# One gather tile in 48 fetched by SyncE row by row, with the loop unrolled by four periods

### What does this kernel compute?

```python
h = maximum(layernorm(x), 0)                  # 6250 nodes x 256
z2 = concatenate([h[src], h[dst]], axis=1)    # 106250 edges, sorted by dst
e = z2 @ W1 + b1
deg = seg(ones)                               # seg: sum over the edges of a node
mean_agg = seg(e) / maximum(deg, 1)
w = eig[:, 0];  s = seg(abs(w)) + 1e-8;  wn = w / s[dst]
dir_av = seg(e * abs(wn))
dir_dx = abs(seg(e * wn) - h)
out = concatenate([h, mean_agg, dir_av, dir_dx], axis=1) @ W2 + b2
out = relu(batchnorm(out * snorm_n) * gamma + beta)
result = x + h + out
```

### What was edited?

The second tile of the fourth group of every even period from period 2 on (17 tiles) is no longer gathered by GpSimd. SyncE loads the tile's 128 indices into `hand_idx`, reads them 16 at a time into registers, and issues for each index one DMA of one row of `h_rows` into one partition of a buffer of its own: 64 rows in each period, two buffers that take turns, issued two periods ahead. TensorE waits for those rows besides the slot's other tiles and takes that tile from the buffer. All engines' loops now hold four periods instead of two. The core of the diff (`...` marks hunks that are left out: semaphores and signatures):

```diff
--- before.py
+++ after.py
@@ -28,6 +28,8 @@
 PLANES = SUMS * PARTS
 GEN_SEGS = 4
 EARLY = 10
+HAND_Q, HAND_T = 3, 1
+HAND_REGS = 16
 REL, DST, ABS_W, W_ = 0, 1, 2, 3
 NORM_EPS = 1e-5
 SUM_EPS = 1e-8
@@ -135,6 +137,8 @@
         early_b = flat[:, 0:16 * (D + 1)].rearrange("p (t n) -> p t n", n=D + 1)
         early_tiles = EARLY * TILES
         assert early_tiles == RING * TILES + 12 + 16
+        hand = [thr[:, 0:D + 1].bitcast(F32), flat[:, 16 * (D + 1):17 * (D + 1)]]
+        hand_idx = sb("hand_idx", [1, 2, P], I32)
         e_mv = sb("e_mv", [P, early_tiles, 2])
         e_std = sb("e_std", [P, early_tiles])
         e_rstd = sb("e_rstd", [P, early_tiles])
...
@@ -261,22 +268,38 @@
                 return periods * NB - margin, 0, last_nb
             return j * NB - margin, 0, NB
 
+        assert periods % 4 == 2 and HAND_Q < rest and HAND_Q % RING == 0
+        assert ((periods * GROUPS + HAND_Q) * TILES + HAND_T + 1) * P <= E
+
+        def hand_buf(r):
+            return r // 2 % 2
+
+        def hand_uses(k, r, per_use):
+            return per_use // 4 * (k + (2 if hand_buf(r) else 0))
+
+        def from_pool(k, b, q):
+            per_two = 2 * (GROUPS // RING) * TILES - (q % RING == HAND_Q % RING)
+            groups_in_period = q // RING + 1 - first_in_slot[q % RING] // RING
+            not_yet = 1 if b else 0 if q >= HAND_Q else 2
+            if q % RING != HAND_Q % RING:
+                not_yet = 0
+            return 16 * per_two // 2 * k + 16 * TILES * groups_in_period + 8 * not_yet
+
         def edge_loop(engine, group, part):
 
-            def period(k, b, n):
+            def period(k, r, n):
                 for q in range(n):
-                    group(k, b, q)
+                    group(k, r % 2, q, r % 4)
                     if not known(k, 0):
-                        part(q, k - 1, 1 - b)
-
-            period(0, 0, GROUPS)
-            period(1, 1, GROUPS)
-            period(2, 0, GROUPS)
-            with engine.Fori(0, (periods - 4) // 2) as i:
-                period(2 * i + 3, 1, GROUPS)
-                period(2 * i + 4, 0, GROUPS)
-            period(periods - 1, 1, GROUPS)
-            period(periods, 0, rest)
+                        part(q, k - 1, 1 - r % 2)
+
+            for k in range(5):
+                period(k, k, GROUPS)
+            with engine.Fori(0, (periods - 6) // 4) as i:
+                for r in range(5, 9):
+                    period(4 * i + r, r, GROUPS)
+            period(periods - 1, periods - 1, GROUPS)
+            period(periods, periods, rest)
             for p in range(rest, GROUPS):
                 part(p, periods - 1, 1)
             for p in range(GROUPS):
@@ -360,7 +383,38 @@
                 sp.dma_start(sn[:, b, 0:w], snorm[bass.ds(start, w), :].rearrange("n k -> k n").to_broadcast([P, w])
                              ).then_inc(sn_loaded[b], 16)
 
-            def group(k, b, q):
+            hand_regs = [sp.alloc_register(f"hand{n}") for n in range(HAND_REGS)]
+
+            def hand_load_idx(k, r):
+                first = (k * (GROUPS * TILES) + (HAND_Q * TILES + HAND_T)) * P
+                sp.dma_start(hand_idx[0:1, hand_buf(r), :], src[bass.ds(first, P)].rearrange("(a e) -> a e", a=1)
+                             ).then_inc(hand_idx_loaded[hand_buf(r)], 16)
+
+            def hand_rows(k, r, half):
+                u = hand_buf(r)
+                for first in range(half * P // 2, (half + 1) * P // 2, HAND_REGS):
+                    sp.reg_load(hand_regs, hand_idx[0:1, u, first:first + HAND_REGS].rearrange("p e -> p e"))
+                    for n, reg in enumerate(hand_regs):
+                        row = sp.snap(reg, min_val=0, max_val=N - 1)
+                        sp.dma_start(hand[u][first + n:first + n + 1, 0:D], h_dram[bass.ds(row, 1), :]
+                                     ).then_inc(hand_gathered[u], 16)
+
+            def hand_part(k, b, r):
+                if b == 0 and not known(k, periods):
+                    sp.wait_ge(hand_idx_loaded[hand_buf(r + 2)], hand_uses(k + 2, r + 2, 16))
+                    if not known(k, 0, 2):
+                        sp.wait_ge(passed, (k - 2) * GROUPS + (HAND_Q + 1 + RING))
+                    carry_waits(sp)
+                    hand_rows(k + 2, r + 2, 0)
+                if b == 1:
+                    hand_rows(k + 1, r + 1, 1)
+                    if not known(k, periods - 1):
+                        hand_load_idx(k + 3, r + 3)
+
+            sp.wait_ge(hand_ones, 2)
+            hand_load_idx(2, 2)
+
+            def group(k, b, q, r):
                 if q == 2:
                     load_rows(k, b)
                     if known(k, 0):
@@ -370,6 +424,7 @@
                         sp.wait_ge(acc_shifted, k)
                         carry_waits(sp)
                         load_acc(k + 2, 1 - b, AHEAD)
+                    hand_part(k, b, r)
 
             edge_loop(sp, group, lambda p, j, b: None)
 
@@ -418,6 +473,8 @@
                 gather_early(g)
             pool.wait_ge(flag_ready, 1)
             pool.wait_ge(bases_set, 1)
+            for u in (0, 1):
+                pool.memset(hand[u][:, D:D + 1], 1.0).then_inc(hand_ones, 1)
             pool.memset(early_b[:, :, D], 1.0).then_inc(early_ones, 1)
             for g in range(2 * RING, EARLY):
                 gather_early(g)
@@ -448,6 +505,8 @@
                 pool.wait_ge(passed, g - EARLY + 2 + RING if known(g, EARLY, EARLY + 1) else 1 + RING if known(g, EARLY + 2) else g + 1)
                 carry_waits(pool)
                 for t in range(TILES):
+                    if q == HAND_Q and t == HAND_T and b == 0:
+                        continue
                     pool.indirect_dma_start(
                         out=ring[:, q % RING * TILES + t, 0:D], out_offset=None, in_=h_dram,
                         in_offset=bass.IndirectOffsetOnAxis(
@@ -507,7 +566,7 @@
             pe.nop()
             pe.sem_inc(passed, RING)
 
-            def sum_group(k, q):
+            def sum_group(k, b, q, r):
                 g = k * GROUPS + q
                 if not known(g, 0, 1):
                     pe.wait_ge(grp_kept, g - 1)
@@ -520,13 +579,21 @@
                     if g == 2 * RING:
                         pe.wait_ge(early_ones, 2)
                 else:
-                    pe.wait_ge(gathered[q % RING], 16 * TILES * (2 * k + (q // RING + 1 - first_in_slot[q % RING] // RING)))
+                    pe.wait_ge(gathered[q % RING], from_pool(k, b, q))
+                has_hand = q == HAND_Q and b == 0 and not known(k, 0)
+                if has_hand:
+                    pe.wait_ge(hand_gathered[hand_buf(r)], hand_uses(k, r, 16 * P))
                 for i in range(RUN_TILES):
                     for u in range(RUNS):
                         t = u * RUN_TILES + i
+                        if was_early:
+                            rows = early(g * TILES + t)
+                        elif has_hand and t == HAND_T:
+                            rows = hand[hand_buf(r)]
+                        else:
+                            rows = ring[:, q % RING * TILES + t, :]
                         last = pe.matmul(group_ps[q % 2][u * COLS:(u + 1) * COLS, :], sel[:, q % 2, t, :],
-                                         early(g * TILES + t) if was_early else ring[:, q % RING * TILES + t, :],
-                                         start=(i == 0), stop=(i == RUN_TILES - 1), tile_position=(0, u * COLS), skip_group_check=True)
+                                         rows, start=(i == 0), stop=(i == RUN_TILES - 1), tile_position=(0, u * COLS), skip_group_check=True)
                 last.then_inc(passed, 1)
 
             def turn_group(g, k):
...
@@ -614,6 +681,7 @@
                 product(p, j, b)
 
             pe.wait_ge(grp_consts, 2)
+            pe.wait_ge(hand_ones, 2)
             pe.wait_ge(ring_ones, 2)
             edge_loop(pe, group, product_and_last)
             product(GROUPS, periods, 0)
...
```

More of the change, by code:

```diff
@@ L211, in build @@
         gathered = sems("gathered", RING)
+        hand_ones = sem("hand_ones")
+        hand_idx_loaded = sems("hand_idx_loaded", 2)
+        hand_gathered = sems("hand_gathered", 2)
         sel_steps = sem("sel_steps")
@@ L601, in product, with group @@
                     add_out(3, sums_of[2], w, out_done)
-            def group(k, b, q):
+            def group(k, b, q, r):
                 g = k * GROUPS + q
-                sum_group(k, q)
+                sum_group(k, b, q, r)
                 if not known(g, 0):
```

### What did one profiled run look like?

How to read it: one execution, slowest core, us unless ns; L and a number is a source line. 1 busy time by engine, 2 the same in 40 slices (tenths; PEclk the granted TensorE clock), 3 DMA queues, 4 the chain that set the end, 5 groups by cost and what they waited for, 6 DMA issues and landing times.

```text
span 1161.4 us, 17923 instructions
## 1 busy us (share of the span) xinstructions
PE 806.1 (69%) x4997; PEld 622.8 (54%) x4997; DVE 682.8 (59%) x1783; ACT 207.5 (18%) x495; POOL 817.7 (70%) x853
## 2 busy tenths in 40 slices
PE   2047777877777777776777678677777777777774
PEld 1025555655555555555555566555555555555564
DVE  3878755555555555565555555555555555555565
ACT  4673011111111111111111111111111111111116
POOL 2774777777777777777777777777777777777700
PEclk9998899888888889999999988988888888899997
DMA  9963444444444454444444444445544444444306
GB/s 291 339 205 95 129 140 142 141 141 141 142 138 142 142 142 139 141 142 140 129 129 136 141 136 142 141 141 143 141 142 141 141 141 142 140 140 141 107 12 221
DMA packets 117123, 170.81 MB, mean 147 GB/s; under 512 B 16779, under 2 KB 90477, under 8 KB 117101
## 3 DMA queue, kind: packets, MB, share of 16 engines
q0 software_dynamic: 39936, 109.11, 32.1%
q1 hardware_dynamic: 75227, 60.58, 17.8%
q10 hardware_dynamic: 1938, 0.85, 0.3%
HBM read 156.84 MB, written 13.64 MB: 147 GB/s over the span
## 4 chain that ended last, share of the span: by engine, by line
POOL 28%; issue 23%; PE 18%; DMA 16%; DVE 7%; ACT 4%; DVEq 2%; SPq 0%; POOLq 0%; ACTq 0%
POOL ring L451 28%; DMA ring<-h_rows,idx 16%; PE bank L527 8%; PE bank L545 5%; PE bank L552 2%; DVEq L1013 2%; PE bank L538 2%; ACT y_t L737 1%; ACT y_t L659 1%; DVE acc L910 1%; PE bank L539 1%; DVE spread_b L925 1%; DVE stats L983 1%; DMA xh<-in_x 1%; ACT ring L693 1%
## 5 line engine op out<-in xcount | busy, mean ns | idle before, releaser
L451 POOL DMA_INDIRECT ring<-h_rows,idx x792 | 773.9, 977 | 255.4 <-issue 222.7
L527 PE MATMUL bank<-ring,sel 128*64 128x257 f32 x1608 | 248.0, 434 | 268.1 <-DMA ring<-h_rows,idx 244.8
L527 PEld LDWEIGHTS bank<-ring,sel 128*64 128x64 f32 x1608 | 110.8, 149 | 346.7 <-issue 211.4
L910 DVE TENSOR_TENSOR acc<-acc,bank 128x189 f32 x416 | 143.9, 346 | 168.0 <-issue 77.4
L705 ACT ACTIVATE grp<-bank 128x257 f32<-128x257 f32 x208 | 80.3, 386 | 817.6 <-PE bank L539 815.8
L925 DVE TENSOR_TENSOR spread_b<-spread_b,bank 128x364 f32<-128x364 f32 (+2 forms) x105 | 55.2, 526 | 221.9 <-PE bank L545 214.1
L545 PE MATMUL bank<-acc,w 128*128 128x182 f32 (+2 forms) x840 | 170.3, 362 | 0.0
L545 PEld LDWEIGHTS bank<-acc,w 128*128 128x128 f32 x840 | 162.0, 232 | 0.0
L552 PE MATMUL bank<-acc,w 128*128 128x182 f32 (+2 forms) x840 | 148.8, 321 | 1.4 <-ACT acc L723 1.4
L552 PEld LDWEIGHTS bank<-acc,w 128*128 128x128 f32 x840 | 130.9, 194 | 1.9 <-ACT acc L723 1.9
L538 PE MATMUL bank<-ident,grp 128*128 128x128 f32 x416 | 99.8, 326 | 33.3 <-DVE acc L910 33.1
(11 more groups left out here) (97 smaller groups left out, 530.0 us busy)
## 6 DMA issues: line engine op xcount, KB each, us to landing
acc<-first_sums SPq DMA_DIRECT2D x34, 819.0 KB, 5.4
ring<-h_rows,idx POOLq DMA_INDIRECT x792
xh<-in_x SPq DMA_DIRECT2D x12, 512.0 KB, 8.6
h_rows<-y_t SPq DMA_DIRECT2D x12, 512.0 KB
out<-xh SPq DMA_DIRECT2D x12, 512.0 KB
h_rows_sb<-h_rows SPq DMA_DIRECT2D x33, 182.0 KB
sn<-in_node_vec SPq DMA_DIRECT2D x33, 91.0 KB, 3.0
w<-in_L_gnn_W SPq DMA_DIRECT2D x1, 1024.0 KB
```

What stands on the lines that cost most here:

```text
L451: pool.indirect_dma_start(out=ring[:, q % RING * TILES + t, 0:D], out_offset=None, in_=h_dram, in_offset=bass.IndirectOffsetOnAxis(ap=idx[ ...
L527: last = pe.matmul(group_ps[q % 2][u * COLS:(u + 1) * COLS, :], sel[:, q % 2, t, :], early(g * TILES + t) if was_early else ring[:, q % RI ...
L910: dve.tensor_tensor(to, to, turned[:, :, u, 0:SEL].rearrange("p h (v n) -> p v h n", v=SUMS), ALU.add).then_inc(added, 1)
```

### How fast was the old version?

| | |
|---|---|
| median of three runs | 1164.62 us |
| the profiled execution's own time | 1163.57 us |
| its span in the profile | 1161.4 us, granted TensorE clock 0.903 on average |
| GpSimd busy | 817.7 us (70%) |
| TensorE busy (matmuls) | 806.1 us (69%) |
| VectorE busy | 682.8 us (59%) |
| DMA engines busy between 400 and 600 us | 47%, 136 GB/s |
| last gather issued | 1104.0 us |
| from one load of node rows to the one two periods on | 481.74 to 542.84 us: 61.1 us |
| SyncE waiting for TensorE's turn of the node rows | 854.1 us |

### What was expected?

GpSimd's gathers were taken to bound the loop: 1164.6 us less 21.4 for 17 gathers plus 6 allowed for late slots and queue crowding gave 1149 us, range 1141 to 1250, provided SyncE kept up.

### Did it help?

The kernel now needs 17.6% more time.

The changed kernel takes 1368.14 us (1366.89 to 1370.31) against 1164.83 us before: ratio 1.1756, 95% interval 1.174 to 1.1772, so 203 us slower (medians of four runs each).

A forecast was written before the change was run, and what follows sets the result against it.

The forecast's parts named there:

- The bound of the kernel before: GpSimd's loop: gathers of 1.26 us each, nearly back to back, set the pace; 17 fewer save 21.4 us.
- The crowding of the DMA queues: Queues the gathers land through: 128 small DMAs per two periods crowd them; 6 us allowed, together with TensorE's late slots.
- The loop's ends: Ends of the loops, halved in number by the change: counted as nothing.
- the price of SyncE's stream: SyncE, two periods: 128 rows, register loads and its own loads sum to 52 to 67 us, limit about 59.8.
- A row: SyncE's stream: issue 0.19 us, address 60 ns and move 29 ns make 0.28 us; 128 of them 36 us.
- The eight loads of 16 registers: SyncE's register loads in two periods: 1.5 to 3.4 us each, eight 12 to 27 us.
- SyncE's older loads: SyncE's own three loads and register load: about 3.5 us in two periods.
- The other side: SyncE needs some 65 us for two periods, TensorE waits for the last rows: about 1245 us; chance of slower 0.45.
- Its two conditions: SyncE: a one-row issue costs no less than 252 ns, and a register load lies in its range's upper half.

### Why was the prediction wrong?

**Main cause.** SyncE, which issues its instructions one after another, can't fetch 128 single rows by row numbers from registers in the time of two periods. It needs 73.0 us where the kernel with 96 of the rows ran at 60.0, so it becomes what bounds the loop. Its stream of rows lasted 16.8 such pairs of periods (82.8 to 1307.3 us), and 16.8 x 13.0 = 218 us, which is what the kernel took over the 1149.9 us of the one with 96 of the rows. With 112 rows it took 1224.1 us at 64.5 us a pair, with 128 rows 1368.1 us. Issuing half as many DMAs that move the same packets and bytes took 1146.8 us, and all 128 issues, of rows fixed in the code, without register loads and address arithmetic took 1148.2 us. So it is SyncE's time for the whole stream, and neither the packets, nor their landing, nor the number of DMAs in flight.

**The bound of the kernel before: right.** GpSimd's gathers, 1.26 us each, set the pace, and 17 fewer were to be worth 21.4 us with some given back. With the tiles taken off GpSimd and no rows from SyncE the kernel took 1147.4 us, where the sum of this term and its allowance had said 1149; that is 19.4 us under the same kernel with all gathers left to GpSimd.

**The crowding of the DMA queues: allowed, and small.** 6 us had been set aside for the rows' DMAs in the queues of the gathers and for TensorE's late slots together. The run without rows, which has no crowding, already gave back 2 of the 21.4 us beside the unrolling's 2.7; the kernel with fixed rows, all 128 DMAs in place, came out at 0.9857 of the kernel before, against 0.9853 for the run without rows: no difference that the intervals resolve.

**The loop's ends, counted as nothing: right for the unrolling alone, not beside the rows.** The unrolled loop without the rows made the kernel slower by 0.25%. In the kernel after, SyncE is the bound and its gaps count: it stands for 2.91 us right behind its branch at 688.51 us, and for 1.18 us soon after it:

```profile
688.46 0.05 SPq L298
688.51 2.91 issue
691.42 0.05 SPq L298
```

The branch was taken back six times, with 3.9 to 4.5 us in these two gaps each time, 25 us in all; since SyncE bounds the loop there, that is by estimate as much of the 203; the seventh time, at 1272.2 us, where the loop was left, no such gap follows. The queue that brings instructions moved one packet during the 2.91 us and none in the 4.5 us before. Over the whole run (packets, MB, share) it moved, in the kernel before, with the unrolling alone, and in the kernel after:

```profile
q14 instruction: 12, 0.10, 0.0%
```

```profile
q14 instruction: 54, 0.44, 0.1%
```

```profile
q14 instruction: 123, 1.01, 0.2%
```

The Trainium skill, "Runtime: NRT & Kernel Launch", section "Instruction fetch mechanics", says that a taken branch to code outside the two pages held makes the sequencer fetch it first; gap, packet and the branch not taken agree with that, though the trace doesn't say for which engine a packet was.

**The step that failed: the price of SyncE's stream.** SyncE's work for two periods was summed to 52 to 67 us, with the lower half called the likelier, against a limit of 59.8. It measured 73.0, above the whole sum, which had three errors:

- A row was put at 0.28 us: 0.19 for the issue, by a line through two larger issues (of 182 and of 62 rows; the prediction says 61, which changes nothing), 0.06 for the address and 0.03 for a move. It took 0.415 in an undisturbed stretch. The issue was 225 ns, so the line fell 35 ns short; the address was 44 ns; and the gaps between the three instructions, 0.12 us for a row, had no term. This alone is 128 x 0.135 = 17 us in each pair of periods, more than the whole excess of 12.9.
- The eight loads of 16 registers were put at 12 to 27 us from VectorE's loads of six registers. The row used, 807 to 1425 ns, is of 12 loads between 480 and 660 us; over the whole run the 70 loads had a median of 832 ns, which would have put the eight near 13 us. On SyncE a load of 16 took 1.23 us, so eight took 9.8: the term was too large even so and hid part of the first error.
- SyncE's older loads were put at 3.5 us by the durations of their issues and of one register load each alone. With address arithmetic, gaps and the load of indices they took 6.4, and the loop's ends, which had no term, some 2.0 more.

The Trainium skill, "SBUF — State Buffer", section "The DMA setup-cost knee", puts the setup of a DMA, sequencer and descriptor generation, at about 50 ns and a few hundred more. The issue's record of 225 ns and the pace of 0.30 us with fixed rows are of that size. Of the 0.415 us with rows from registers, 0.19 lie outside the issue's record: the address, the move and the gaps.

**The other side was named, by other causes and too short.** That TensorE would wait for the last rows each time was foreseen, at 65 us for two periods and 1245 us in all. Its two conditions didn't come: an issue of one row took 225 ns and not 252 or more, and a register load 1.23 us, below the 1.5 to 3.4 allowed. The gaps made it slow instead. Nor did the sums fit: with an issue of 252 ns, the address, the move, register loads in their upper half and the older loads, its own terms give 67 to 74 us and not 65, and 17 x 5 us on 1149 are 1234 and not 1245. The sum's own upper end of 67 us, 7.2 over the limit, would have given 1149 + 17 x 7.2 = 1271 us, outside the range that stopped at 1250.

The trace of before had a warning: gaps of 40 to 60 ns ahead of each of SyncE's first instructions, at 0.66 to 5.74 us, and such gaps add up when a stream has three instructions for every row. A forecast so close to a limit should have given the far side more than 0.45 and a longer reach.

### What carries over to other kernels?

Before giving a sequencer a stream of small DMAs, take the time from the start of one to the start of the next, gaps and register work included, and not the sum of the instructions' durations; then compare the whole stream with the period that must hide it, and leave room, since past that limit each microsecond is paid in every period. Here three quarters of the rows were nearly free (2.6 us) and the last quarter cost 218 us. Where the limit is near, fewer issues helped (64 of two partitions: 1146.8 us), and so did issues that need no register (1148.2 us).

### What was not expected of the hardware?

- A load of 16 registers took 1.23 us on SyncE where a load of one took 0.437, so an estimate of 53 ns for each further register. The Trainium skill, "Runtime: NRT & Kernel Launch", section "Instruction fetch mechanics", gives about 200 ns for a register even in bulk, for the loads that the runtime makes from HBM; these loads from SBUF took 77 ns for each of the 16, so that figure doesn't carry over to them.
- An issue that writes one partition costs SyncE nearly what an issue that writes two does (225 and 237 ns), and without registers it still comes only every 0.30 us.
- Behind the taken branch of a loop whose body held 256 such issues SyncE stood for 3.9 to 4.5 us in two gaps; behind the same branch not taken no gap longer than 0.05 us follows.
- 2176 small DMAs beside 775 gathers cost nothing that can be measured: with the rows fixed in the code the ratio was 0.9857 (0.9829 to 0.9884), without any rows 0.9853 (0.9836 to 0.9869).
